# Layer 0's turned copy: made by ScalarE from PSUM in the first three steps, by transfers in the others

## The edit

In steps 0, 1 and 2 (`BY_ACT = 3`) ScalarE writes the turned tile itself, by four more relus of 32 partitions from `Z0`, in two halves in the two places of the sequence after the one in which it finishes layer 0. The relu of the direct half, which hands `Z0` back, moves behind them. The transfers remain from step 3 on. GpSimd's wait before step 3's gathers is kept as a bare wait; the one before step 4's gathers is gone with its transfer.

```
+    BY_ACT = 3
...
-            for s in range(STEPS): ...
-                if s > 2:
-                    turn_h(pool, s - 2)
+                if s == 3:
+                    pool.wait_ge(h_ready, 4)
+                if s - 2 >= BY_ACT:
+                    turn_h(s - 2)
...
-                if s == 0:
-                    turn_h(sp, 0)          # sync queue
...
+            def turn_layer0(s, half):
+                w = WIDE[s]
+                if s == 0:
+                    act.wait_ge(h_first_half, 2)
+                for part in range(2):
+                    to, first = half * H + part * TURN, (1 - part) * TURN
+                    nc.scalar.activation(hs[to:to + TURN, s % 2, 1, 0:w], Z0[first:first + TURN, 0:w], ACT.Relu,
+                                         bias=bias_sb[first:first + TURN, B_0:B_0 + 1]).then_inc(h_turned, 1)
+
+            def direct_layer0(s):
+                w = WIDE[s]
                 if s >= 2:
                     act.wait_ge(summed, sum(CHUNKS[:s - 1]))
                 nc.scalar.activation(direct[H:O, s % 2, 0:w], Z0[H:O, 0:w], ACT.Relu, ...)
...
                     if q == END[0][s] + (ACT_Z0 if s else 0):
                         finish_layer0(s)
+                    if s < BY_ACT:
+                        for half in range(2):
+                            if q == END[0][s] + (ACT_Z0 if s else 0) + 1 + half:
+                                turn_layer0(s, half)
+                    if q == END[0][s] + (ACT_Z0 if s else 0) + (2 if s < BY_ACT else 0):
+                        direct_layer0(s)
...
-                    dve.wait_ge(h_in[slot] if s else first_h_in, 32 * loads(s) if s else 32)
+                    if s < BY_ACT:
+                        dve.wait_ge(h_turned, 4 * (s + 1))
+                    else:
+                        dve.wait_ge(h_in[slot], 32 * ((s - BY_ACT) // 2 + 1))
```

More of the change, by code:

```diff
@@ L232, in build @@
         x_in = [[sem(f"x{i}{i + 1}_in_{n}") for i in range(0, NX, 2)] for n in ("even", "odd")]
+        h_turned = sem("h_turned")
         h_in = [sem("h_turned_in_even"), sem("h_turned_in_odd")]
-        first_h_in = sem("first_h_turned_in")
         wf_step = sem("wf_step")
@@ L319, in wait_fold @@
             engine.wait_ge(fold_in[s % 2], 16 * loads(s))
-        def turn_h(queue, s):
-            queue.wait_ge(h_ready, 2 * (s + 1))
-            if s == 0:
[L325 to L329, removed]
         block = ctx.enter_context(nc.Block())
@@ L423, in _, with turn_h @@
             pool.wait_ge(rows_ready, 1)
+            def turn_h(s):
+                pool.wait_ge(h_ready, 2 * (s + 1))
+                w = WIDE[s]
+                for to, first, n in ((0, TURN, P - TURN), (P - TURN, 0, TURN)):
+                    pool.dma_start(hs[to:to + n, s % 2, 1, 0:w], hs[first:first + n, s % 2, 0, 0:w])\
+                        .then_inc(h_in[s % 2], 16)
             for s in range(STEPS):
@@ L439, in _ @@
             for s in (STEPS - 2, STEPS - 1):
-                turn_h(pool, s)
+                turn_h(s)
         @block.scalar
```

## The computation

```
e = stack([tbl_f[ids[:, f]] for f in range(32)], axis=1)     # (2048, 32, 32)
h = x = e
for W, b in ((W0, b0), (W1, b1), (W2, b2)):                  # 128, 128, 1 outputs
    z = relu(einsum('bhd,bmd,ohm->bod', h, x, W) + b)
    h, direct = z[:, :64], z[:, 64:]                         # all of z for the last
    directs.append(direct)
z = sum(concatenate(directs, axis=1), axis=-1)
y = relu(relu(concat(z, dense_ctx) @ W_top1 + b_top1) @ W_top2 + b_top2) @ W_top3
```

## Where the time went without the edit

| | before |
|---|---|
| median of 3 runs | 336.58 us (334.88 to 336.58) |
| profiled execution, its own time | 332.94 us |
| its span, slowest core | 331.1 us |
| TensorE matmul busy | 306.0 us (92%) |
| VectorE busy | 269.9 us (82%) |
| ScalarE busy | 192.1 us (58%) |
| GpSimd busy | 91.4 us (28%) |

### Profiler output for the unedited kernel

How to read it: one execution, slowest core, us unless ns; L and a number is a source line. 1 busy time by engine, 2 the same in 40 slices (tenths; PEclk the granted TensorE clock), 3 DMA queues, 4 the chain that set the end, 5 groups by cost and what they waited for, 6 DMA issues and landing times.

```text
span 331.1 us, 3353 instructions; the slowest of 8 cores (327.1 to 331.1 us)
## 1 busy us (share of the span) xinstructions
PE 306.0 (92%) x920; PEld 168.6 (51%) x920; DVE 269.9 (82%) x248; ACT 192.1 (58%) x697; POOL 91.4 (28%) x85
## 2 busy tenths in 40 slices
PE   0876999898499999999999999999999999999997
PEld 0542444444155555556455645564556555555574
DVE  3226797866699889998999899999999899988840
ACT  4033133743453579666867687758784778478532
POOL 4662008708300680058004810382010001000000
PEclk9979899999599999999999999999999999999997
DMA  6596928459849974984397629871978002900000
GB/s 124 94 229 113 278 85 225 141 146 332 280 149 268 252 206 114 280 237 133 99 272 223 169 61 259 240 201 53 243 227 229 2 0 58 259 0 2 1 0 0
DMA packets 17637, 52.03 MB, mean 157 GB/s; under 512 B 3137, under 2 KB 8786, under 8 KB 13906
## 3 DMA queue, kind: packets, MB, share of 16 engines
q1 hardware_dynamic: 13634, 45.89, 48.5%
q0 software_dynamic: 3264, 4.99, 7.0%
q10 hardware_dynamic: 720, 0.93, 1.3%
HBM read 44.53 MB, written 3.08 MB: 144 GB/s over the span
## 4 chain that ended last, share of the span: by engine, by line
PE 72%; DMA 8%; DVE 3%; issue 3%; ACT 3%; POOL 0%; SPq 0%; DVEq 0%; ACTq 0%
PE Z_even L769 26%; PE Z_odd L769 23%; PE Z L769 16%; DMA hs<-hs 8%; PE G L782 2%; PE Z_even L824 2%; DVE low L656 1%; PE S L791 1%; DVE plain L647 1%; ACT r L522 1%; PE Z L740 1%; PE Z L797 1%; PE Z_odd L797 1%; ACT hs L483 1%; DVE raw L647 0%
## 5 line engine op out<-in xcount | busy, mean ns | idle before, releaser
L474 ACT ACTIVATE high<-raw 128x1024 fp32r<-128x1024 f32 (+2 forms) x61 | 60.1, 994 | 75.8 <-DVE raw L647 67.5
L436 POOL DMA_INDIRECT gath<-table,rows_sb x64 | 82.0, 1282 | 20.3 <-issue 16.7
L769 PE MATMUL Z_even<-plain,w_sb 128*128 128x512 f32 x168 | 80.2, 616 | 3.0 <-DVE plain L647 3.0
L656 DVE TENSOR_TENSOR low<-raw,high 128x1024 fp32r<-128x1024 f32 x53 | 64.9, 1224 | 5.7 <-ACT high L474 5.7
L647 DVE TENSOR_TENSOR plain<-xs,hs 128x1024 f32<-128x1024 f32 (+2 forms) x45 | 59.8, 1337 | 4.8 <-ACT hs L483 3.9
L769 PE MATMUL Z<-plain,w_sb 128*128 128x512 f32 x128 | 59.3, 601 | 3.3 <-DVE plain L647 2.7
L769 PE MATMUL Z_odd<-plain,w_sb 128*128 128x512 f32 x132 | 60.5, 594 | 0.0
L328 POOL DMA_DIRECT2D hs<-hs x16 | 8.6, 544 | 165.3 <-ACT hs L483 165.3
L769 PEld LDWEIGHTS Z_even<-plain,w_sb 128*128 128x128 f32 x168 | 32.4, 196 | 37.0 <-issue 34.5
L647 DVE TENSOR_TENSOR raw<-xh,hs 128x1024 f32<-128x1024 f32 x39 | 46.9, 1220 | 4.3 <-DMA hs<-hs 4.1
L511 ACT ACTIVATE direct<-direct 128x32 f32<-128x32 f32 x224 | 47.7, 214 | 0.2
(11 more groups left out here) (82 smaller groups left out, 267.9 us busy)
## 6 DMA issues: line engine op xcount, KB each, us to landing
xs<-fields_scratch SPq DMA_DIRECT2D x14, 1024.0 KB, 8.7
xh<-fields_scratch SPq DMA_DIRECT2D x14, 1024.0 KB, 7.8
y<-fields_scratch SPq DMA_DIRECT2D x7, 512.0 KB, 4.6
xf<-fields_scratch SPq DMA_DIRECT2D x7, 512.0 KB, 10.6
fields_scratch<-gath SPq DMA_DIRECT2D x21, 128.0 KB
hs<-hs POOLq DMA_DIRECT2D x7, 384.0 KB
xh<-fields_scratch SPq DMA_DIRECT2D x4, 512.0 KB, 8.1
gath<-table,rows_sb POOLq DMA_INDIRECT x64
```

Source lines behind the costliest of these rows:

```text
L436: nc.gpsimd.indirect_dma_start(gath[:, slot, g * D:(g + 1) * D], None, table, bass.IndirectOffsetOnAxis(rows_sb[:, at:at + 1], 0)).then_in ...
L474: nc.scalar.activation(to, src, ACT.Copy).then_inc(high_done, 1)
L656: nc.vector.tensor_tensor(low[:, place, 0:w], raw[:, of, 0:w], high[:, place, 0:w].bitcast(f32), ALU.subtract).then_inc(low_done, 1)
L769: last = nc.tensor.matmul(Z[:, cols], weights, features[:, cols], start=(at + k == 0), stop=end and k == len(passes) - 1)
```

## On the chip

The edit saved 3.3% of the run time.

The changed kernel takes 324.84 us (median of 4 runs, 323.89 to 325.20) against 335.73 us (4 runs, 334.44 to 336.58) for the kernel before. The ratio is 0.967, with a 95% interval of 0.963 to 0.972: 10.9 us less. Averaged over the eight cores and over the runs, the span is 318.3 us, and 329.3 us in seven later runs of the kernel before: 11.0 us less. In a run the slowest core, which sets the metric, lies 4 to 5 us above the mean of its cores after the change and 3 to 6 us before.

What follows compares the result with a forecast made beforehand. The prediction held TensorE busy without a gap from about 88 us until the tail. Gains of 3.1 us (steps 0 and 1) and 5.6 (step 2) sum to 8.7; less 1, 336.6 becomes 328.9 us, range 325.5 to 333.0.

Steps and rivals of the forecast that it cites:

- Only the gaps of the first three steps can be won: TensorE is busy without a gap from about 88 us to the tail, so only earlier gaps, about 10.7 us, count.
- Steps 0 and 1, forecast 3.1 us together: TensorE's waits for the turned copy, 1.4 us in step 0 and 1.0 in step 1, with shorter ones, go.
- shorter waits beside them: Further short TensorE waits in steps 0 and 1, estimated at some 0.7 us.
- Step 2, forecast 5.6 us: In step 2, 5.4 us for TensorE's gap plus 2.2 for the low clock, less 2.0 for a new gap.
- The gap of 5.43 us: TensorE's gap in step 2, as layer-2 product v stands behind VectorE's waiting product; to be won.
- The forecast new gap of 2.0 us: In step 2 ScalarE's added relus delay z1h to 81.6 us; TensorE's G matmuls, reached at 79.58, wait 2.0 us.
- no low clock: Behind the new 2.0 us gap of step 2, TensorE was expected not to fall to the low clock.
- One microsecond off for far fields reached sooner: 1 us taken off the gain for far-field loads that VectorE now reaches sooner.
- the freed gathers: Part of the slower case: step 4's gathers, freed from a wait, crowd field loads; 339 us in all, chance slower 0.03.

## Afterwards

### Why the prediction was right in its direction and too small

The measured 324.8 us lies below the forecast range of 325.5 to 333.0 us, around 328.9. The change won 10.9 us, and 7.7 were forecast; of the 4.1 us between forecast and measurement 0.85 is the kernel before, 335.7 us in the comparison for the 336.6 that the forecast started from.

**The main cause of the outcome.** Units 8 to 15 of layer 1 need a copy of layer 0's output turned by 32 partitions. Where VectorE waited for it, the transfer took 8.5 to 14 us from ready data to use in the first three steps; as four relus it takes ScalarE 2.8 us in the short steps and 4.5 in the full one. That VectorE, and TensorE behind it, no longer stand for this copy is the gain. With relus in step 0 alone the mean span of the cores fell from 329.3 to 323.6 us (5.7), with steps 0 and 1 to 322.6 (1.0 more), with all three to 318.3 (4.3 more). Steps 1 and 2 alone gave 5.6.

**"Only the gaps of the first three steps can be won": right.** From step 3 to step 4 the kernel takes 34.0 to 34.1 us on the mean core before and after.

**Steps 0 and 1, forecast 3.1 us together: the term that failed, and all of it in step 0.** The forecast was 1.4 us for step 0, 1.0 for step 1 and 0.7 for shorter waits beside them; they measured 5.7 and 1.0 us. The mechanism was right and this term's size was wrong, because the prediction took step 0's wait from core 7 alone, the slowest by its span in that execution, where TensorE stood 1.4 us. That core's layer 0 had come 5.7 us late in that step (29.8 us against 24.1 on core 3), but the copy landed there no later than elsewhere, so VectorE waited only 2.5 us for it and 5.3 to 7.8 us on six of the other cores. On core 3 TensorE stood 7.70 us and then ran at the low clock, its next four plain matmuls in 3.22 us for 1.88. All cores got the copy at 35.6 to 39.8 us if they had to wait for it. Core 7 and core 5, whose layer 0 came as late (30.0 us) and which waited for no copy at all, were the two untypical cores in this stretch. For such a core the small wait was the right size: in the changed kernel's execution core 1 came late, at 29.6 us, and was at step 1 at 45.4 us, 2.5 us ahead of where core 7 had been, while the seven others were there at 40.2 to 43.9 us. Which core is late changes from one execution to the next, so the gain of the mean core is near what the other six show.

**Step 2, forecast 5.6 us and 1 us off for the far fields, 4.6 in all: right in its size, not in every part.** It measured 4.3. The gap of 5.43 us was the second longest of eight (4.1 to 5.6), which was a little too much, and it closed. The forecast new gap of 2.0 us, in which TensorE waits for `z1h`, the half of layer 1's output that layer 2 needs, is there on every core, 1.9 us. That no low clock follows it held on five cores, where the four matmuls behind the gap take 1.88 us, and missed on three, where they take 3.14, 3.43 and 3.22. That is 1.3 to 1.5 us on each of the three and some 0.5 us on the mean of the eight, an estimate from these durations.

**One microsecond off for far fields reached sooner: there, but too much for most cores.** VectorE waits 3.8 us ahead of its first far tile in step 2 on core 5, and TensorE feels 0.5 and 1.1 us of it. On five others VectorE waits 0.7 to 2.3 us there, and TensorE shows no gap behind it. With step 4's gathers held back as before the mean span was 318.7 us, so within the noise the freed gathers neither helped nor harmed.

**Was it a freed queue? No.** With the sync queue made to wait for layer 0 in step 0, as its transfers had made it, the mean span was 318.7 us against 318.3, though the wait came late enough in the queue to hold it by some 0.5 us at most. More telling, VectorE in the kernel before waited for no field load between 30 and 68 us on any core. With step 0's transfers kept and only moved to ScalarE's queue, right behind the relus, the mean span fell by 3.3 us but the kernel's time not measurably (ratio 0.998, 0.994 to 1.002). On the four cores where the copy was issued ahead of the four near field loads of step 1 VectorE did not wait; where one or all of these loads had been issued first it waited 1.9 to 4.6 us, with up to 10 us from issue to use. That the slowest cores are those with the wait is so for two of the slowest three, and not shown beyond that.

**What one transfer costs here.** The two transfers of a full step, issued by GpSimd, carry 384 and 128 KB, and in the changed kernel the larger takes 5.1 to 7.3 us from issue to landing, by the medians of the eight cores. In step 0 of the kernel before, 192 KB took 6.5 to 8.3 us on seven cores, and 3.5 us on core 5, where it was issued last. The field loads share the DMA engines: these were busy 0.81 to 0.87 of the time between 25 and 39 us. The Trainium skill's page "DMA: Bandwidth & Descriptors", in "Anatomy of one DMA — SWDGE (gpsimd) path", fits one transfer as about 2.0 us plus its bytes at 436 GB/s; for 384 KB that is an estimate of 2.9 us. The trace has about twice that, and the measurement decides.

### What to carry to other kernels

On several cores a wait is the difference of two times: when data are needed and when they land. Before sizing it from the profile's core, read the same wait on every core; the slowest core by span may be one that had it little. The same goes for what follows a new gap: one core's matmuls at the high clock do not speak for the other seven. A copy within SBUF that is issued behind large loads can take 8.5 to 14 us until it is used, and an engine with idle time that can read the source in PSUM made it here in 2.8 to 4.5 us. And judge by the mean core and the slowest core both: moving step 0's transfers to another queue gained 3.3 us on the first and nothing measurable on the metric.

### What was not expected of the hardware

Late cores were not late at step 1: in the kernel before core 7 got there at 47.8 us, with the mean of 47.95, although its layer 0 of step 0 came 5.7 us behind core 3's, as the others stood for data that landed at about the same time. With that wait gone a late core is the last at step 1, at 45.4 us with the others at 40.2 to 43.9. It does not show at the end: over the runs the spans of one execution lie 5.8 to 11.3 us apart before the change and 7.9 to 8.3 after.

The changed kernel's core 5, the slowest, VectorE and TensorE in step 0:

```profile
35.31 1.23 DVE L669 TENSOR_TENSOR plain<-xs,y 128x1024 f32<-128x1024 f32 x1 [3.69 <-issue]
...
37.72 0.86 PE L791 MATMUL Z_even<-low,w_high 128*128 128x512 f32 x2 [3.77 <-DVE low L678]
38.38 3.48 PE L791 MATMUL Z<-plain,w_sb 128*128 128x512 f32 x4
```

VectorE now waits 3.69 us for something that the profile doesn't name, ahead of the product that reads step 1's fields `y` and `xs`; on cores 0, 4 and 6 such a product waits 1.79, 2.48 and 1.06 us and the profile names the `xs` load. With the copy in time, these loads are what VectorE meets next.

The length of TensorE's gap does not tell alone whether the clock falls. Behind the 3.77 us here four matmuls take 3.48 us. Behind gaps of 1.92 to 1.94 us in step 2 they take 1.88 us on five cores and 3.14 to 3.43 on three, and behind one of 2.50 us in step 0 on core 4 they take 1.88. The Trainium skill's page "TensorE: Matmul & The Clock Gate", in "Part 1: The HAM clock gate (the "warmup" mystery)", gives an idle TensorE half of the pulses, 1.2 GHz for 2.4. The trace agrees as to the two levels, as the slow four take up to 1.85 times as long.
